# Decoder of two layers on eight cores: order inside a feed-forward slot, an early context tile, and delta values one pass behind the keys

## The edit

In the feed-forward, ScalarE copies the product turns of t-2 at the head of slot t (before: those of t-1 near its end), takes the silus, copies the input, and rounds the product of t-1 after that (before: first of all). VectorE does its part of the product turns of t-2 first, then two gated products, then the scales of product t-1 between the second and the third (before: those of t at the end of the slot). TensorE's program and GpSimd's are as they were. The two buffers for context tiles are taken before the linear attention, which fetches the first tile behind its own inputs. In the delta attention the projection, taps, silu and turn of values are done for pair it - 1 instead of it - 2, at the same places of a pass; the turned values have three buffers instead of two.

```diff
             sp.dma_start(squares[:, :, :], A["squares"]).then_inc(squares_in, 16)
             sp.dma_start(x_tok[:, :, :], A["x"].rearrange("(t p) m -> p t m", p=P)).then_inc(tokens_in, 16)
             sp.dma_start(w_o[:, :, :], A["wo_t"].rearrange("(c p) n -> p c n", p=P)).then_inc(w_o_in, 16)
+            ctx_tok, ctx_t, ctx_in, ctx_t_in = first_ctx
+            sp.dma_start(ctx_tok[0][:, :], A["ctx"][0:P, :]).then_inc(ctx_in[0], 16)
+            sp.dma_start(ctx_t[0][:, :], A["ctx_tiles"][0].rearrange("p c n -> p (c n)")).then_inc(ctx_t_in[0], 16)
             for b in range(1, B):
 
                 sp.wait_ge(*pe_did.now(b - 2, f"v{TPB - 1}"))
...
                     gate_norm, live = rows
                     sp.dma_start(gate_norm[:, :], A["gate_norm"].partition_broadcast(P)).then_inc(rows_in, 16)
                     sp.dma_start(live[:, :], A["live"]).then_inc(rows_in, 16)
+                if t == 0:
+                    continue
                 if t >= 2:
                     sp.wait_ge(*scored.now(t - 2, f"score{KT - 1}"))
                 sp.dma_start(ctx_tok[t % 2][:, :], A["ctx"][bass.ts(t, P), :]).then_inc(ctx_in[t % 2], 16)
...
             turned_x(0)
             round_x(1)
             for t in range(TILES + 4):
+                if has(t - 2):
+                    turned_h(t - 2, 0)
+                if has(t):
+                    silu_gate(t, 0)
+                if has(t - 2):
+                    turned_h(t - 2, 2)
+                if has(t):
+                    silu_gate(t, 1)
+                    silu_gate(t, 2)
+                if has(t + 1):
+                    turned_x(t + 1)
                 if has(t - 1):
                     round_h(t - 1)
                 if has(t):
-                    for k in range(3):
-                        silu_gate(t, k)
-                if has(t + 1):
-                    turned_x(t + 1)
-                if has(t):
                     square_sum(t)
-                if has(t - 1):
-                    turned_h(t - 1, 0)
-                    turned_h(t - 1, 2)
                 if has(t + 2):
                     round_x(t + 2)
                 if has(t - 4):
...
             scaled_input(0)
             scaled_input(1)
             for t in range(TILES + 3):
+                if has(t - 2):
+                    turned_h(t - 2)
                 if has(t):
                     gated(t, 0)
+                    gated(t, 1)
+                if has(t - 1):
+                    product_scales(t - 1)
+                if has(t):
+                    gated(t, 2)
                 if has(t - 3):
                     sums(t - 3)
-                if has(t):
-                    gated(t, 1)
-                    gated(t, 2)
-                if has(t - 1):
-                    turned_h(t - 1)
                 if has(t + 2):
                     scaled_input(t + 2)
-                if has(t):
-                    product_scales(t)
...
-    SOLVED, SCANNED = 2, 3
+    VALUED, SOLVED, SCANNED = 1, 2, 3
...
-            k_tok, v_tok = [ap.rearrange("p (n d) -> p n d", d=P) for ap in spare[0:TOKENS]], ring("v_tok", 2, [P, N64, P])
+            k_tok, v_tok = [ap.rearrange("p (n d) -> p n d", d=P) for ap in spare[0:TOKENS]], ring("v_tok", 3, [P, N64, P])
...
-                            pe.wait_ge(*dve_value[s].now(i - SOLVED - 1, "tap3"))
+                            pe.wait_ge(*dve_value[s].now(i - VALUED - 1, "tap3"))
-                            pe.wait_ge(*dve_key[s].now(some(i + SOLVED), "tap3"))
+                            pe.wait_ge(*dve_key[s].now(some(i + VALUED), "tap3"))
...
-                        pe.wait_ge(*act_turn_v.now(i - 1, "half0"))
+                        pe.wait_ge(*act_turn_v.now(i, "half0"))
-                        pe.wait_ge(*act_turn_v.now(i - 1, "half1"))
+                        pe.wait_ge(*act_turn_v.now(i, "half1"))
...
-                    pe.wait_ge(*act_keys_inv.now(i, f"half{h}"))
+                    pe.wait_ge(*act_keys_inv.now(i - 1, f"half{h}"))
+                    pe.wait_ge(*act_turn_v.now(i - 1, f"half{h}"))
...
-                    new = rhs if c else v_tok[i % 2][:, 0, :]
+                    new = rhs if c else v_tok[i % 3][:, 0, :]
...
 
                 gates_and_decays()
                 for it in range(PAIRS + SCANNED):
-                    a, n, r = it, it - SOLVED, it - SCANNED
+                    a, w, n, r = it, it - VALUED, it - SOLVED, it - SCANNED
 
                     def keys(s, half):
                         if has(a):
                             project(a, s, K, half, pe_key)
 
                     def values(s, half):
-                        if has(n):
-                            project(n, s, V, half, pe_value)
+                        if has(w):
+                            project(w, s, V, half, pe_value)
 
                     def scan(step, c):
                         if has(r):
...
                         else:
                             own_gates(a // 2)
                     scan(grow, 5)
-                    if has(n):
-                        turn_v(n, 0)
+                    if has(w):
+                        turn_v(w, 0)
                     scan(recall, 6)
-                    if has(n):
-                        turn_v(n, 1)
+                    if has(w):
+                        turn_v(w, 1)
                     scan(grow, 6)
                     scan(recall, LAST)
                     if has(a) and a % 2 == 1:
...
                     act.wait_ge(*pe_turn_v.now(i, f"half{h}"))
-                    act.wait_ge(*dve_scan.now(i - 2, f"rhs{LAST}"))
-                    act.activation(v_tok[i % 2][:, quarter(h), :].rearrange("p n d -> p (n d)"), turn_bank[h][:, :], ACT.Copy) \
+                    act.wait_ge(*dve_scan.now(i - 3, f"rhs{LAST}"))
+                    act.activation(v_tok[i % 3][:, quarter(h), :].rearrange("p n d -> p (n d)"), turn_bank[h][:, :], ACT.Copy) \
                         .then_inc(*act_turn_v.step(f"half{h}"))
...
                         turned_k(n, 1)
                     if has(a):
                         silu_k(a, 1)
+                    if has(w):
+                        tap(w, 0, V, v_lin, act_value, pe_value)
+                        silu_v(w, 0)
+                        tap(w, 1, V, v_lin, act_value, pe_value)
                     if has(n):
-                        tap(n, 0, V, v_lin, act_value, pe_value)
-                        silu_v(n, 0)
-                        tap(n, 1, V, v_lin, act_value, pe_value)
                         inverted_keys(n, 0)
                         inverted_keys(n, 1)
-                        silu_v(n, 1)
+                    if has(w):
+                        silu_v(w, 1)
                     if has(a) and a % 2 == 0:
                         tap_q(a // 2)
-                    if has(n):
-                        turned_v(n, 0)
-                        turned_v(n, 1)
+                    if has(w):
+                        turned_v(w, 0)
+                        turned_v(w, 1)
                     if has(a):
                         if a % 2 == 0:
                             silu_q(a // 2)
...
                     if has(n):
                         doubled(n)
                     scan(remain, 3)
-                    if has(n):
-                        conv_taps(n, 0, V, v_lin, act_value, dve_value)
+                    if has(w):
+                        conv_taps(w, 0, V, v_lin, act_value, dve_value)
                     scan(carry, 3)
                     scan(remain, 4)
                     if has(a):
                         scaled_gram(a)
                     scan(carry, 4)
-                    if has(n):
-                        conv_taps(n, 1, V, v_lin, act_value, dve_value)
+                    if has(w):
+                        conv_taps(w, 1, V, v_lin, act_value, dve_value)
                     scan(remain, 5)
                     scan(carry, 5)
                     if has(n):
...
         psum = [ctx.enter_context(nc.psum_tensor(f"bank{i}", [P, 512], F32)) for i in range(8)]
         with ExitStack() as whole:
             x_tok = sb("x_tok", [P, TILES, D], whole)
-            linear_attention(nc, A, x_tok, squares, columns, psum)
             with ExitStack() as fetched:
+                ctx_tok, ctx_t = ([sb(f"{n}{d}", [P, D], fetched) for d in range(2)] for n in ("ctx_tok", "ctx_t"))
+                ctx_in, ctx_t_in = ([fetched.enter_context(nc.semaphore(f"{n}{d}")) for d in range(2)] for n in ("ctx_in", "ctx_t_in"))
+                first_ctx = (ctx_tok, ctx_t, ctx_in, ctx_t_in)
+                linear_attention(nc, A, x_tok, squares, columns, psum, first_ctx)
                 pieces, width = KT + 2, A["gate_t"].shape[1]
                 w_tern = fetched.enter_context(nc.sbuf_tensor("w_tern", [P, pieces, width], BF16))
```

(16 more changed lines are left out.)

## What the kernel has to compute

```python
# cross attention: heads of 64 rows, softmax over n
qk = jnp.einsum('bdm,bdn->bmn', qh, kh) * scale
ret = jnp.einsum('bmn,bcn->bcm', _softmax(qk), vh)
...
# ternary feed-forward, INTER = 1408; bit_linear: rms_norm, activation_quant to 8 bits, weights to -1, 0, 1
y = bit_linear(x, gate_w, gate_norm_w)
gate, up = jnp.split(y, 2, axis=-1)
h = gate * jax.nn.sigmoid(gate) * up
return bit_linear(h, down_w, down_norm_w)
...
# gated delta rule, 16 heads of 128; q, k, v: projection, causal convolution of 4 taps, silu
def step(S, inp):
    q_t, k_t, v_t, g_t, b_t = inp
    S = S * jnp.exp(g_t)[..., None, None]
    kv_mem = jnp.einsum('bhk,bhkv->bhv', k_t, S)
    delta = (v_t - kv_mem) * b_t[..., None]
    S = S + jnp.einsum('bhk,bhkv->bhkv', k_t, delta)
    o_t = jnp.einsum('bhk,bhkv->bhv', q_t, S)
    return (S, o_t)
```

## Baseline

| what | value |
|---|---|
| time, median of 3 runs | 2236.56 us (2230.78 to 2322.84) |
| the profiled execution | 2229.24 us |
| its span, the slowest core | 2227.7 us (the cores: 2201.9 to 2227.7) |
| TensorE busy over the span | 1906.1 us, 86% |
| VectorE, ScalarE, GpSimd busy | 1192.4, 753.2, 853.2 us |
| TensorE busy from 1200 to 1600 us (delta passes) | 373.5 of 400 us |
| granted TensorE clock there | 0.94 |
| TensorE waits from 640 to 850 us for VectorE's `tf_h` | 31.0 us in 12 waits |
| third gate chunk of two slots in a row begins | 706.53 and 719.86 us |
| product turns begin, next slot's gates begin | 709.66 and 713.64 us |
| scaled inputs of cross attention: begin, time of both | 301.98, 2.04 us |

### Profiler output for the unedited kernel

One profiled execution on the slowest core, in us unless ns is written; L12 is line 12 of the kernel. 1 busy time (PEld: TensorE's weight loads), 2 busy tenths in 40 slices (PEclk: granted clock), 3 DMA queues, 4 the chain that ended last, 5 costly groups with the idle time before them and its releaser, 6 DMA issues. The chain is left out here.

```text
span 2227.7 us, 41215 instructions; the slowest of 8 cores (2201.9 to 2227.7 us)
## 1 busy us (share of the span) xinstructions
PE 1906.1 (86%) x11828; PEld 1021.8 (46%) x11828; DVE 1192.4 (54%) x2455; ACT 753.2 (34%) x1528; POOL 853.2 (38%) x2400
## 2 busy tenths in 40 slices
PE   8999879988577766599999999999999999976874
PEld 3444424444244443255555545455554554443552
DVE  0554456687466643365556555555565655543225
ACT  1111126656455542233333333333333333321111
POOL 1110102243334422565555655556565555640000
PEclk9999978899888887799999999999999999976887
DMA  7000033010000010212212122121212112013800
GB/s 217 19 19 0 0 119 104 30 39 25 14 1 1 1 51 15 46 28 49 53 32 53 26 50 46 40 48 28 54 36 50 37 39 53 18 23 95 250 1 10
DMA packets 148074, 101.37 MB, mean 46 GB/s; under 512 B 113296, under 2 KB 122640, under 8 KB 146576
## 3 DMA queue, kind: packets, MB, share of 16 engines
q1 hardware_dynamic: 146128, 89.03, 15.8%
q10 hardware_dynamic: 1728, 9.71, 1.5%
HBM read 89.27 MB, written 8.91 MB: 44 GB/s over the span
## 5 line engine op out<-in xcount | busy, mean ns | idle before, releaser
L1269 PE MATMUL bank<-da_x_t,da_weights 128*128 128x512 f32 x1024 | 551.7, 666 | 4.7 <-DVE da_conv_q L1831 3.5
L1685 POOL TENSOR_TENSOR da_blocks_inv<-da_blocks_inv,da_outer_product 128x60 f32<-128x60 f32 (+24 forms) x992 | 283.9, 286 | 142.2 <-POOL da_outer_product L1682 0.2
L1269 PEld LDWEIGHTS bank<-da_x_t,da_weights 128*128 128x128 f32 x1024 | 189.7, 206 | 178.1 <-issue 165.2
L1682 POOL TENSOR_TENSOR da_outer_product<-da_blocks_inv,x_tok 128x60 f32<-128x60 f32 (+24 forms) x496 | 136.5, 275 | 172.0 <-DMA x_tok<-da_grams 103.2
L1682 POOL TENSOR_TENSOR da_outer_product<-da_blocks_inv,da_blocks_in 128x60 f32<-128x60 f32 (+24 forms) x496 | 136.5, 275 | 166.2 <-DMA da_blocks_in<-da_grams 97.1
L1810 DVE SCALAR_TENSOR_TENSOR da_rhs<-bank,da_scales,da_v_tok 128x128 f32<-128x128 f32 x224 | 78.4, 350 | 214.2 <-PE bank L1349 214.2
L1349 PE MATMUL bank<-da_state,da_k_feat 128*64 128x128 f32 x896 | 102.2, 303 | 71.6 <-DVE da_state L1803 50.6
L1753 DVE SCALAR_TENSOR_TENSOR da_k_lin<-bank,da_taps,da_k_lin 128x511 f32<-128x511 f32 (+2 forms) x192 | 143.7, 749 | 35.3 <-ACT da_k_lin L1521 17.7
L1753 DVE SCALAR_TENSOR_TENSOR da_v_lin<-bank,da_taps,da_v_lin 128x511 f32<-128x511 f32 (+2 forms) x192 | 143.6, 748 | 19.6 <-ACT da_v_lin L1521 2.4
L1803 DVE SCALAR_TENSOR_TENSOR da_state<-da_state,da_decay_end,bank 128x128 f32<-128x128 f32 x384 | 115.3, 342 | 56.6 <-PE bank L1343 56.5
L1349 PEld LDWEIGHTS bank<-da_state,da_k_feat 128*64 128x64 f32 x896 | 49.6, 139 | 184.5 <-issue 184.5
(11 more groups left out here) (319 smaller groups left out, 3261.6 us busy)
## 6 DMA issues: line engine op xcount, KB each, us to landing
da_weights<-qkvz_dram SPq DMA_DIRECT2D x16, 768.0 KB, 5.5
da_blocks_in<-da_grams SPq DMA_DIRECT2D x64, 128.0 KB, 3.1
x_tok<-da_grams SPq DMA_DIRECT2D x64, 128.0 KB, 3.0
raw<-gate_t_dram ACTq DMA_DIRECT2D x4, 1408.0 KB, 15.0
x_tok<-x_dram SPq DMA_DIRECT2D x1, 4096.0 KB, 27.7
xa_ctx_tok<-ctx_dram SPq DMA_DIRECT2D x16, 256.0 KB, 3.0
xa_ctx_t<-ctx_tiles_dram SPq DMA_DIRECT2D x16, 256.0 KB, 2.7
da_weights<-qkvz_dram SPq DMA_DIRECT2D x16, 256.0 KB, 3.2
```

Source lines behind the costliest of these rows:

```text
L1269: mm = pe.matmul(project_bank[s][:, :], weights[h % 2][:, SLOT[which], c, :], x_t[:, c, S * bp + s, :], start=c == 0, stop=c == KT - 1)
L1682: pool.tensor_tensor(product, inverse[:, at:ROWS, m:m + 1].to_broadcast(shape), blocks[:, m:m + 1, 0:m].to_broadcast(shape), ALU.mult).the ...
L1685: pool.tensor_tensor(inverse[:, at:ROWS, 0:m], inverse[:, at:ROWS, 0:m], product, ALU.subtract) \
```

## Forecast, written ahead of the run

It took TensorE's order and the late rounding to set the feed-forward slot, and TensorE, 93% busy, the delta passes. From a base of 2230 to 2237 us, 8 - 8 - 1 gave 2231 us, 8 times in 10 between 2208 and 2248.

## On the chip

Run time went up by 0.75%.

The changed kernel takes 2246.45 us (median of 21 runs) beside 2231.07 us for the kernel before in the same rounds. The ratio is 1.0075, with a 95% interval of 1.0046 to 1.0103: 10 to 23 us slower. The ratio compares executions in the fast state alone, in which no die stands back at a lower clock, and so it differs a little from the quotient of the two medians.

The account below looks back on a forecast made before the run.

Parts of the forecast that it names:

- the first term: Feed-forward: the new order was to cost 0.5 us more a slot, over 16 slots about 8 us more.
- The feed-forward's round trip: Feed-forward slot: chunks 3.6, silu and product 1.6, scales 2.9, rounding 1.6, turns and down 4.0 to 4.1, together 13.8 us.
- the removed wait: Feed-forward: TensorE's 2.6 to 2.9 us a slot for the first gated product goes; alone it promises 40 us less.
- The last term: Feed-forward slot, end of the round trip: turns and down matmuls with hand-offs take 4.0 to 4.1 us.
- the sum of 13.8 us: Feed-forward: length forecast for a slot in the new order, beside 13.3 us before.
- The delta stage: Delta attention: only the ends move, the steady passes stay; 8 us less.
- the 64 steady passes: Delta stage: TensorE is busy 93% and waits for the scan, not value tiles, so these passes stay as they are.
- the wait for the first solved block: Start of the delta stage: the first values go into TensorE's 11.8 us wait, part of the 8 us less.
- the last-but-one pass: End of the delta stage: it loses its value projections, 9.8 us in four groups, part of the 8 us less.
- The context tile: Start of cross attention: fetched early, but scaled inputs are there only about 1.3 us sooner, so 1 us less.
- The strongest: Delta passes: earlier value turns and taps hold the scan up 0.8 us in each of 64, giving 2285 us.

## Looking back

### Why the prediction was right or wrong

The forecast was 2231 us, no measurable change, as a sum of +8 us in the feed-forward, -8 us at the ends of the delta stage and -1 us at the first context tile. The kernel became slower by a ratio of 1.0075, 16.7 us, because the first term was +27. The median of 2246.45 us still lies within the stated 2208 to 2248 us, and that is owed to the width of the range: the first term was wrong by 19 us.

**The main cause.** In the changed kernel ScalarE's rounding of a product stands, with the scales that it needs, behind the second gated product of the next tile, while TensorE still turns that product before anything else it could do. TensorE therefore idles 4.35 us in each feed-forward slot, its granted clock falls from 1.00 to 0.50, and the turns and down matmuls behind the idle stretch take 4.9 to 6.6 us instead of 4.0. A slot went from 13.3 to 15.65 us and the stage from 221.7 to 248.7 us. The new feed-forward order put alone into the kernel before costs the same 27 us (ratio 1.012, 1.010 to 1.0141); filling the idle stretch with 16 useless matmuls brings the stage down to 219.6 us.

**The feed-forward's round trip: right in form, one term mis-sized.** The prediction said that the removed wait would come back as a wait for the late rounding, and summed two chunks, silu and product, scales and rounding to 9.7 us before the turns can start. They started 9.92 us after the gates (697.07 to 706.99). The last term, turns and down matmuls with hand-offs in 4.0 to 4.1 us, was the step that failed: it measured 6.03 us in that slot (706.99 to 713.02), between 4.9 and 6.6 in others. It had been read from a slot in which that work ran at clock 1.00, and was put behind an idle stretch of 4.35 us. The sign was in the rows of before: the third gate chunk, behind 2.92 us of idleness, took 2.72 us for 8 matmuls of 384 columns, 0.34 us each, while 16 of 512 columns took 3.62 us, 0.23 us each; the window gives it a clock of 0.50. A step of the same slot was slow after a wait, and the prediction moved the wait without moving the slowness. The same trace also had turns and down matmuls at a low clock. Windows of core 5 before, from the turns to the next gates, and then the whole slot behind them (start and end, length, busy us of PE, PEld, DVE, ACT, POOL with instructions, granted clock, DMA share, GB/s):

```profile
669.53:674.25 4.72, 4.72 (x24) 3.37 (x23) 3.41 (x7) 3.24 (x6) 3.71 (x5) 0.75 0.00 0
674.25:686.25 12.00, 9.11 (x51) 5.00 (x50) 8.59 (x18) 7.56 (x11) 4.48 (x6) 1.00 0.01 2
```

How the loss splits: with the idle stretch filled and the order unchanged the slot is 13.53 us, 0.2 us more than before. The filled slot keeps the late rounding but not the low clock, so of the 2.3 us that a slot grew 2.1 hang on the clock, and the sum of 13.8 us for the new order was about right for a kernel at full clock. It was set against 13.3 us, though, which has a low clock in it: the second window above is a slot of before at full clock, and it takes 12.00 us. At full clock on both sides the new order costs 1.5 us a slot, three times the forecast 0.5.

**The delta stage: right in kind, and about right in size.** No change was forecast in the 64 steady passes; they took 1097.4 us before and 1097.2 us after between first and last block matmul. The values were to fill the wait for the first solved block and to leave the last-but-one pass, for 8 us. The wait fell from 11.81 to 5.04 us, but the first block matmul of the stage came only 1.7 us sooner, and it did so as well (2.0 us) in a kernel whose values had not moved, so no gain is shown there. The end of the stage gave 4.9 us, and the stage as a whole took 7 us less in the mean of four executions with the shift than in two without it. Of the 9.8 us of projections that left the last-but-one pass only half came back as time: with them gone TensorE waits 0.6 and 0.86 us in most steps of that pass for VectorE's part of the scan, as it does in the last pass, and it has a low clock there too. Its 32 matmuls on the solved blocks took 3.68 us at 0.50 instead of 1.96 us at 1.00.

**The context tile: right.** 1 us was forecast, since the scaled inputs come only 1.3 us before the tile. The first matmul now waits for them, and follows the start of the first scaled input by 1.41 us instead of 2.59 us in the mean of the cores, 1.2 us less.

**The named ways to slower.** The strongest was a scan held up by 0.8 us in each of 64 delta passes; the passes took the same time as before. A low clock behind the new wait was not among them.

### What to carry to other kernels

A wait moved along TensorE's program can take the low clock with it: cost the matmuls behind the new wait at the lower clock, from a row in which matmuls behind a wait ran there. When silus and products are put first, ask what TensorE turns next, and place its scales and rounding to be ready by then: here the same instructions made slots of 15.65 us or, with two calls moved, of 11.54 us. And where two parts of a change pull in opposite directions, run the larger one alone: with it undone, the kernel took 1.002 of the time before (0.9977 to 1.0064), which shows no gain from the rest, while alone it cost 1.012 (1.010 to 1.0141).

### What the runs showed of the hardware

Sixteen useless bf16 matmuls, 3.62 us of TensorE time in each of 16 slots, made the feed-forward 29.1 us shorter, since the clock stayed at 1.00 behind them.

The length of a wait alone doesn't tell what the clock will be behind it. In the kernel before, on core 5, the third gate chunk ran at 0.50 behind waits of 2.92 and 2.60 us, and at 1.00, in 1.46 instead of 2.72 us, behind one of 2.67 us.

Turns profit from the clock as well: eleven f32 turns of 128x128 took 2.58 us at 0.50 and 1.39 us at 1.00. The Trainium skill (TensorE: Matmul & The Clock Gate, section "Part 4: PE-mode transpose") says of transposes in the transpose mode that the full clock does not engage for them; here the full clock held through these turns behind the bf16 matmuls, and the measurement decides.

The cross attention, which no run changed beyond its first tile, took about 264 us or about 279 us, by core. In the profiled execution of before the granted clock from 330 to 430 us was 0.81 on cores 4 to 7, with TensorE busy all the time, and 0.98 to 1.00 on the others. It isn't always a whole die: with the idle stretch filled, cores 0, 1, 4 and 5 had 0.81 there and took 279 to 281 us, while 2, 3, 6 and 7 had 1.00 and took 263 us. That is about as much as the whole change moved, and is why single executions of these kernels can't be compared by their span.
